# Graph network kernel: rows loaded a step sooner, iota in PSUM, and picks that end in a masked sum on VectorE

## The diff under test

The rows of codes are asked for one step sooner in SyncE's queue. The iota of pass 0's comparisons moves from bf16 in SBUF to fp32 in PSUM. The rival matmul and the maximum go: VectorE multiplies the candidates with a mask (one comparison with an iota in PSUM for each chunk) and sums them. 11 columns are picked in place of 10, in groups of 3, 3, 3, 2 in place of 4, 4, 2, and 14 are gathered.

```diff
     SLOTS = [2, 2, 2, 2, 4]
-    PK = [0, 10, 10, 0, 0]
+    PK = [0, 11, 11, 0, 0]
     NPK = max(PK)
...
     JC = C * JR
-    GRP = [(4 * i, min(4, NPK - 4 * i)) for i in range((NPK + 3) // 4)]
+    GRP = [(0, 3), (3, 3), (6, 3), (9, 2)]
     NGR = len(GRP)
     HALF = [(0, 12), (12, CH - 12)]
-    NCOL = 2 * NPK
+    NCOL = NPK
     PRIOR = [3, 3, 2, 2, 5]
...
         tabo = sb("tabo", [P, NJ * 17])
+        rsel = late[:, 0:NCH * NPK]
+        sel = shared[:, 0:NPK * JR].rearrange("p (t r) -> p t r", r=JR)
+        chosen = big2[:, 0:6 * JC].rearrange("p (g t c r) -> p g t c r", g=2, t=3, r=JR)
         w0blk = tabo[:, 0:8 * HID].rearrange("p (k h) -> p k h", h=HID)
...
+        iota_ps = PS[:, 7, P:2 * P]
+        iota_jr = PS[:, 7, 512 - JR:512]
+
         block = ctx.enter_context(nc.Block())
...
                     load(l, 0, s)
-                    if l and s >= 2:
-                        spread_rows(l, 0, s - 2)
+                    if l and s:
+                        spread_rows(l, 0, s - 1)
                     if s >= LAG:
...
                         if l:
-                            if s >= 2:
-                                spread_rows(l, it, s - 2)
+                            if s:
+                                spread_rows(l, it, s - 1)
                             else:
-                                spread_rows(l, it - 1, s + S - 2)
+                                spread_rows(l, it - 1, S - 1)
                         if s >= LAG:
...
                 if l:
-                    for s in (S - 2, S - 1):
-                        spread_rows(l, IT - 1, s)
+                    spread_rows(l, IT - 1, S - 1)
                 for s in range(S - LAG, S):
...
             pool.tensor_copy(identb[:, :], ident[:, :])
-            pool.tensor_copy(identh[:, :], ident[:, :])
-            pool.tensor_copy(iota_q[:, :], iota_f[:, :]).then_inc(ev["pool_consts"], 1)
+            pool.tensor_copy(identh[:, :], ident[:, :]).then_inc(ev["pool_consts"], 1)
             pool.wait_ge(ev["order_known"], 1)
...
                                     for k in range(2):
-                                        pe.matmul(o, poneh[0:NQ, m, c], tparts[0:NQ, k, m * JC:m * JC + JC],
-                                                  start=m == 0 and k == 0, stop=False)
-                                last = pe.matmul(o, poneh[0:JR, BK, c], rival[0:JR, :], start=False, stop=True)
+                                        last = pe.matmul(o, poneh[0:NQ, m, c], tparts[0:NQ, k, m * JC:m * JC + JC],
+                                                         start=m == 0 and k == 0, stop=m == BK - 1 and k == 1)
                             last.then_inc(picks, 1)
...
                         for m in range(BK):
-                            act.activation(pdist[:, m, :], code[:, 0:NPK * P], ACT.Abs, bias=negbank[:, m:m + 1])
-                        act.activation(pdist[:, BK, :], code[:, NPK * P:2 * NPK * P], ACT.Abs,
-                                       bias=negbank[:, 0:1]).then_inc(rows_used, 1)
+                            last = act.activation(pdist[:, m, :], code[:, 0:NPK * P], ACT.Abs, bias=negbank[:, m:m + 1])
+                        last.then_inc(rows_used, 1)
                         act.drain()
...
-            for c in range(C):
-                dve.tensor_scalar(rival[:, JR * c:JR * c + JR], ident[:, 0:JR], -1.0, BIG, ALU.add, ALU.mult)
-            dve.drain()
-
             for h in range(2):
...
             dve.tensor_tensor(BASE[Q, :], PSF[0:NQ, 0:NF], X[Q, :], ALU.add).then_inc(ev["root_used"], 1)
+            dve.tensor_copy(iota_ps, iota_f[:, :])
             pair = image[Q, :].rearrange("p (r c) -> p r c", c=2 * C)
...
                 h = late[:, nk:2 * nk].rearrange("p (k t) -> p k t", t=NPK)
-                codes = flat_h.rearrange("p (k d t) -> p k d t", d=2, t=NPK)
+                codes = flat_h[:, 0:nk].rearrange("p (k t) -> p k t", t=NPK)
...
                 whole(h, f, JR)
-                dve.scalar_tensor_tensor(codes[:, :, 0, :], h, float(P), g, ALU.mult, ALU.add)
-                then(dve.scalar_tensor_tensor(codes[:, :, 1, :], h, -float(JR), f, ALU.mult, ALU.add))
+                then(dve.scalar_tensor_tensor(codes, h, float(P), g, ALU.mult, ALU.add))
+                then(dve.scalar_tensor_tensor(g, h, -float(JR), f, ALU.mult, ALU.add))
                 dve.drain()
...
                             dve.wait_ge(hist_done, it * S + (s + 1))
-                            dve.tensor_tensor(ohq[:, :, :], bc_r(iota_q[:, 0:NQ], CH), bc_c(dq[:, k], NQ), ALU.is_equal)
-                            dve.tensor_tensor(ohr[:, :, :], bc_r(iota_q[:, 0:NJ], CH), bc_c(dr[:, k], NJ),
+                            dve.tensor_tensor(ohq[:, :, :], bc_r(iota_ps[:, 0:NQ], CH), bc_c(dq[:, k], NQ), ALU.is_equal)
+                            dve.tensor_tensor(ohr[:, :, :], bc_r(iota_ps[:, 0:NJ], CH), bc_c(dr[:, k], NJ),
                                               ALU.is_equal).then_inc(ohr_built, 1)
...
                 y = PICKED.index(l)
+                then(dve.tensor_copy(iota_jr, iota_f[:, 0:JR]))
+
+                def pick_sum(s, i):
+                    t0, w = GRP[i]
+                    return dve.tensor_reduce(gatv(s, l)[:, CH - n + t0:CH - n + t0 + w, :], chosen[:, i % 2, 0:w], AXX, ALU.add)
+
                 with dve.Fori(0, IT) as it:
...
                         chunk_in(l, it, s)
+                        r = rsel[:, bass.ds(it * (S * NPK) + NPK * s, NPK)]
+                        then(dve.tensor_tensor(sel, bc_r(iota_jr, NPK), bc_c(r, JR), ALU.is_equal))
+                        dve.drain()
                         for i, (t0, w) in enumerate(GRP):
...
                             b = 4 * (i % 2)
-                            dve.tensor_reduce(gatv(s, l)[:, CH - n + t0:CH - n + t0 + w, :],
-                                              PS[:, b:b + w, 0:JC].rearrange("p t (c r) -> p t c r", r=JR),
-                                              AXX, ALU.max).then_inc(picks_free, 1)
+                            dve.tensor_tensor(chosen[:, i % 2, 0:w], PS[:, b:b + w, 0:JC].rearrange("p t (c r) -> p t c r", r=JR),
+                                              sel[:, t0:t0 + w].unsqueeze(2).to_broadcast([P, w, C, JR]), ALU.mult
+                                              ).then_inc(picks_free, 1)
+                            if i:
+                                pick_sum(s, i - 1)
+                            dve.drain()
+                        pick_sum(s, NGR - 1)
                         dve.drain()
```

More of the change, by code:

```diff
@@ L163, in build_gnn @@
         words = wide[:, 0:TILES].bitcast(I32)
-        flat_h = wide[:, CH * P:CH * P + NCOL * NCH // 2].bitcast(F16)
+        flat_h = wide[:, CH * P:CH * P + (NCOL * NCH + 1) // 2].bitcast(F16)
         flip_b = wide[:, CH * P:CH * P + CH * P // 2].bitcast(BF16)
@@ L185, in build_gnn @@
         hot = sb("hot", [P, 2 * CH * P], F32R)
-        poneh = hot[:, 0:(BK + 1) * NPK * P].rearrange("p (m n) -> p m n", m=BK + 1)
+        poneh = hot[:, 0:BK * NPK * P].rearrange("p (m n) -> p m n", m=BK)
         oneh = hot[:, :].rearrange("p (h n) -> p h n", h=2)
-        rival = sb("rival", [P, JC], F32R)
         tparts = sb("tparts", [P, 2, NF], F32R)
@@ L204, in build_gnn @@
         tri = sb("tri", [P, P])
-        iota_q = sb("iota_q", [P, P], BF16)
         iota_f = sb("iota_f", [P, P])
@@ L235, in build_gnn @@
         dist = big1[:, :].bitcast(BF16).rearrange("p (h n) -> p h n", h=2)
-        pdist = big1[:, 0:(BK + 1) * NPK * P // 2].bitcast(BF16).rearrange("p (m n) -> p m n", m=BK + 1)
+        pdist = big1[:, 0:BK * NPK * P // 2].bitcast(BF16).rearrange("p (m n) -> p m n", m=BK)
         X = sb("X", [P, NF])
```

## What the kernel has to compute

```python
# pass 0 (L0): weights made from edge_attr
messages = einsum('ei,eio->eo', x[src], (relu(edge_attr @ W1 + b1) @ W2 + b2).reshape(-1, 16, 16))
out = segment_sum(messages, dst) + x @ root
# passes 1 and 2 (L1), each: gather rows of a table, weight them, sum by target
msg = xw[row] * norm[:, None];  out = segment_sum(msg, col)
# pass 3 (L2): one of 230 relation matrices for each edge, then a norm and a tanh of each message
msg_tan = einsum('ei,eio->eo', h_tan[src], rel_weight[etype]) + rel_emb[etype]
# pass 4 (L3): one of 90 relation matrices for each edge
msg = einsum('ei,eio->eo', h[src], W_rel[rel_type]) * e;  out = segment_sum(msg, dst)
```

## Baseline

| | us |
|---|---|
| time, median of 3 runs (19934.92 to 19940.91) | 19938.73 |
| the profiled execution's own time | 19959.89 |
| its span | 19958.1 |

### One profiled run, no edit

How to read it: one execution, slowest core, us unless ns; L and a number is a source line. 1 busy time by engine, 2 the same in 40 slices (tenths; PEclk the granted TensorE clock), 3 DMA queues, 4 the chain that set the end, 5 groups by cost and what they waited for, 6 DMA issues and landing times.

```text
span 19958.1 us, 173433 instructions
## 1 busy us (share of the span) xinstructions
PE 11664.7 (58%) x54473; PEld 9449.1 (47%) x54473; DVE 10337.2 (52%) x11022; ACT 6711.3 (34%) x5442; POOL 13459.0 (67%) x13642
## 2 busy tenths in 40 slices
PE   5666666666999977999963333333333233333332
PEld 4555555554777766777743333333333233333332
DVE  6666666663333332333335555555555466666664
ACT  1111111113555644665533333333333122222221
POOL 6777777776666656666656555555555577777776
PEclk8888888887999998999986666666666555555555
DMA  1111111111222111222211111111111122222221
GB/s 31 26 25 25 25 25 25 25 24 37 47 47 48 47 38 40 47 47 47 48 38 29 31 31 30 31 31 32 30 30 31 32 47 45 47 47 45 47 47 33
DMA packets 820175, 725.19 MB, mean 36 GB/s; under 512 B 440043, under 2 KB 738619, under 8 KB 819369
## 3 DMA queue, kind: packets, MB, share of 16 engines
q1 hardware_dynamic: 384006, 583.04, 8.8%
q0 software_dynamic: 436000, 140.61, 8.3%
HBM read 556.23 MB, written 166.38 MB: 36 GB/s over the span
## 4 chain that ended last, share of the span: by engine, by line
POOL 35%; PE 30%; issue 12%; DVE 8%; DVEq 6%; ACTq 4%; DMA 3%; ACT 2%; SPq 1%; POOLq 0%
POOL deep L569 32%; PE PS L724 21%; PE PS L726 5%; PE PS L783 4%; DVEq L926 4%; DVE big L1132 3%; DMA wide<-edge_types 3%; POOL deep L578 2%; ACTq L884 2%; ACT deep L892 2%; ACTq L894 2%; DVE deep L1281 1%; DVEq L1104 1%; DVEq L1137 1%; DVE acc L1103 1%
## 5 line engine op out<-in xcount | busy, mean ns | idle before, releaser
L569 POOL DMA_INDIRECT deep<-table,idx x13125 | 12977.6, 989 | 6031.2 <-issue 3894.4
L724 PE MATMUL PS<-tparts,hot 125*128 125x400 f32 x20000 | 4346.4, 359 | 441.6 <-DVE deep L1281 268.9
L1132 DVE TENSOR_TENSOR big<-PS,deep 128x768 f32<-128x768 f32 (+4 forms) x2750 | 2986.1, 1086 | 2814.2 <-PE PS L783 2223.5
L724 PEld LDWEIGHTS PS<-tparts,hot 125*128 125x128 f32 x20000 | 3501.6, 189 | 949.9 <-issue 614.7
L783 PE MATMUL PS<-wx,hot 115*128 115x272 f32 x12500 | 1937.1, 318 | 3173.0 <-ACT hot L901 2950.9
L783 PEld LDWEIGHTS PS<-wx,hot 115*128 115x128 f32 x12500 | 1830.2, 215 | 3279.8 <-issue 2977.1
L783 PE MATMUL PS<-w,hot 90*128 90x256 f32 x6250 | 1517.2, 428 | 2651.5 <-DVE big L1132 2448.0
L892 ACT ACTIVATE deep<-wide,negrel 128x3200 bf16<-128x3200 bf16 x375 | 1096.8, 2956 | 5567.5 <-DMA wide<-edge_types 5567.2
L1281 DVE TENSOR_REDUCE deep<-PS 128x64 f32<-128x1600 f32 x750 | 1160.5, 1547 | 3456.1 <-PE PS L726 3456.1
L685 PE MATMUL PS<-w0b_sb,big 128*128 128x256 f32 x6250 | 1946.8, 463 | 1419.4 <-DVE big L1132 1381.2
L783 PEld LDWEIGHTS PS<-w,hot 90*128 90x128 f32 x6250 | 1370.3, 326 | 2798.2 <-DVE big L1132 2605.2
(11 more groups left out here) (268 smaller groups left out, 5884.8 us busy)
## 6 DMA issues: line engine op xcount, KB each, us to landing
deep<-table,idx POOLq DMA_INDIRECT x13125, 2.4
wide<-edge_types SPq DMA_DIRECT2D x250, 800.0 KB, 4.2
wide<-pick_codes SPq DMA_DIRECT2D x250, 640.0 KB, 3.8
running<-msg SPq DMA_DIRECT2D x250, 212.5 KB, 2.0
running<-msg SPq DMA_DIRECT2D x250, 200.0 KB, 1.9
running<-msg SPq DMA_DIRECT2D x125, 400.0 KB, 2.5
wide<-in_edge_attr SPq DMA_DIRECT2D x125, 200.0 KB
idx<-in_src SPq DMA_DIRECT2D x625, 12.5 KB
```

The costliest lines, as they stand in the source:

```text
L569: pool.indirect_dma_start(g[:, j, 0:GW[l]], None, tab_dram[l][:, :], bass.IndirectOffsetOnAxis(ap=idx[:, s, j:j + 1], axis=0)).then_inc(ga ...
L724: pe.matmul(o, poneh[0:NQ, m, c], tparts[0:NQ, k, m * JC:m * JC + JC], start=m == 0 and k == 0, stop=False)
L1132: dve.tensor_tensor(products(j), matv(l, j, n), xs, ALU.mult).then_inc(mats_free, 1)
```

## Forecast, written ahead of the run

The prediction took GpSimd's gathers as the bound in the first stage and, after the change, in relation stage 3, and TensorE in the pick passes. Savings of 510 + 1200 + 575 = 2285 us gave 17650 us, range 17350 to 18150.

## On the chip

Change in run time: -12.8%.

The kernel takes 17388.13 us (median; 17383.89 to 17396.09) against 19939.63 us before, timed on the same chip: 2551 us less, a ratio of 0.8721 with a 95% interval of 0.8711 to 0.8730.

The account below looks back on a forecast made before the run.

Parts of the forecast that it names:

- Pass 0: the gathers stretched beside the comparisons: First stage: with the iota in PSUM no gather stretches; 31.2 us a chunk in place of 35.3, 510 us less.
- Pass 3: rows asked for too late: Relation stage 3: rows asked a chunk sooner make GpSimd's 31.2 us the bound against 40.9; about 1200 us less.
- The 30 us that I gave the rest of the loop: Relation stage 3: with rows asked sooner, the loop would take 30 us, below GpSimd's 31.2 us.
- Passes 1 and 2: the step that failed in size: Pick passes: TensorE stays the bound, 19.2 us a chunk against 21.5; 575 us less.
- The mis-sized term: Pick passes, TensorE: eight table matmuls take 1.67 us of a 2.05 us column; eleven columns make 18.4 to 20.1 us.
- a narrow fit: Pick passes: GpSimd's 14 gathers take 17.5 us a chunk and fit narrowly, as does VectorE's 15 to 16 us.
- the pause of 1.3 us a chunk: Pick passes: TensorE's wait for VectorE to free the banks, about 1.3 us a chunk, goes with four evenly alternating groups.
- The way to slower: Pick passes: TensorE at its lower clock, 35 us a chunk, kernel 21600 us; chance of slower 0.05.

## Looking back

### Why the prediction was right, and where its terms were off

**Main cause.** The change takes away, in four of five passes, what kept the kernel above the pace of GpSimd's gathers, one each 1.25 us (0.94 and a pause of 0.30). A chunk now takes 31.65, 17.58, 17.59, 31.58 and 31.80 us, where the gathers alone (25, 14, 14, 25, 25 of them) need 31.2, 17.5, 17.5, 31.2 and 31.2. The chain that ended last is 97% gathers and their pauses (in 1000 us of the second pick pass 99.9%, where before it was 95% TensorE's matmuls). With one picked column fewer, and so one gather more, a chunk of the pick passes took 1.3 to 1.4 us more, although TensorE and VectorE had less to do. The forecast was 17650 us, from 2285 us saved; 2551 us were saved. What I said would be removed was removed, but in the pick passes the bound afterwards is GpSimd and not TensorE as I had it. That the sum came out closer than its worst term is in part luck: two terms were 62 and 78 us too large, the third 400 us too small.

**Pass 0: the gathers stretched beside the comparisons.** I said that only the gathers beside the two comparisons with both inputs in SBUF stretch, and that this stops when one input comes from PSUM. Forecast 510 us less, measured 448. The mechanism held: with the iota in PSUM the comparisons take the same 3.40 and 2.75 us and the gathers beside them 0.94 us in place of 4.03 and 2.37. With a fp32 iota in SBUF in the changed kernel, all of it came back (a gather of 3.08 us, the pass at 4372.6 us against 4372.5 before the change). The Trainium skill, page "SBUF — State Buffer", section "SBUF: two separate sides", says that VectorE and GpSimd share one pair of SBUF ports, and that a VectorE instruction with two SBUF inputs holds it for its whole length, where it starts first, against a GpSimd instruction that reads SBUF; by that rule the place of the operand decides, and the trace agrees (4.03 and 3.08 us with both inputs in SBUF, 0.94 with one in PSUM). The term was 62 us too large because I put the pass at 31.2 us a chunk, and it came to 31.65: shorter operations of VectorE with both inputs in SBUF are left. A gather beside the 0.91 us addition of the bias term and the scan behind it takes 1.58 us, and the mean gather of this pass is 962 ns, 18 ns above the plain 944: over 25 gathers the 0.45 us that I missed.

**Pass 3: rows asked for too late.** I said that the codes' rows, asked for a chunk sooner, would be there in time and leave GpSimd's gathers as the bound. Forecast 1200 us less, measured 1122. With that edit alone on the old kernel the pass took 3923.7 us against 5037.9 and the kernel 18820.85 us; with it taken back from the new one, the pass took 5036.7. The size was a little off because I took 40.9 us a chunk for a pass that ran at 40.63, and again 31.2 for the floor that is 31.58. The 30 us that I gave the rest of the loop stayed untested: VectorE now waits 9.15 us for the chunk's last gather.

**Passes 1 and 2: the step that failed in size.** I made TensorE the bound after the change too, with eleven columns of 1.67 to 1.83 us. Forecast 575 us less for both, measured 975 (21.52 to 17.58 us a chunk, where I said 19.2). The mis-sized term is the column on TensorE: I read 1.67 us for eight table matmuls, from the first one's start to the rival's start. That stretch already holds part of the hand-over to the rival's matmul (the ninth, which subtracted 1e38 from the wrong candidates). Without it, 88 matmuls ran in 16.29 us, 1.48 us a column. A column of nine at 2.04 us thus paid 0.56 us for the ninth, three times the 0.185 us of another. So TensorE fell below the gathers' 17.5 us, and they, which I had called a narrow fit, became the bound. VectorE, for which I had 15 to 16 us, was busy 13.5 us a chunk. The parts of the 3.94 us: four smaller groups alone on the old kernel, with the rival's matmul kept, brought 21.52 to 20.37 us; ten columns without that matmul and with the earlier rows took 18.9 us, already at the pace of 15 gathers; the eleventh column, which saves a gather, brought the last 1.3 to 1.4 us. How the middle 1.4 to 1.5 us divide between the matmul and the rows was not measured.

**What I said of waits there was half right.** I expected the pause of 1.3 us a chunk to go. With the four smaller groups alone it did; in the changed kernel TensorE again stands about 1.3 us a chunk, now because VectorE waits for the chunk's last gather. It costs nothing: the chain that ended last there is gathers and their pauses alone.

**What I left out: the rows also serve the pick passes.** I credited the earlier rows to pass 3 alone. On the old kernel that is so (2668 us a pass with or without). In the changed kernel, with the rows late again, passes 1 and 2 took 2324 and 2325 us in place of 2180: 18.75 us a chunk, about 145 us for each pass, with TensorE waiting for ScalarE's one-hots up to 3.4 us and running its next matmuls at its lower clock: of the 1.17 us more a chunk some 0.76 are longer matmuls and 0.44 more waiting. Of the 1410 us that taking the rows back cost, 1121 are pass 3 and 288 are these two. The edits do not add up: this one is worth 1120 us alone and 1410 us with the rest.

**The way to slower** was TensorE at its lower clock in the pick passes, 21600 us. The granted clock was 1.00 there, as before, so it did not come. With ten columns, where TensorE waits up to 6.6 us, it was 0.91 to 0.92, and the chunk stayed at the gathers' pace; with the rows late again it was 0.95 to 0.96, and there TensorE's matmuls were 48% of the chain that ended last. In that run a wait of 2.96 us was followed by the lower clock; the waits of about 1.3 us in a chunk of the changed kernel were not.

### What to carry to other kernels

Write down for each stage the floor of every engine, and price a change by the next floor above zero gain, not by what it removes: here the edits to unlike stages all ended on the same 1.25 us a gather. Where GpSimd issues the gathers, keep one input of VectorE's long two-input operations in PSUM, even a constant. A broadcast that depends on a chunk's end belongs in the queue as early as its buffer allows; whether that pays shows only at the new pace, so test it again after each other gain.

### What the runs showed that I had not expected

- One matmul of another shape (25 rows of weights in place of 125) between runs of eight cost 0.56 us of TensorE's time a column, where one of the eight costs 0.185 us. Weight loads were idle 0.27 us before it and 0.20 us after it. Whether its number of rows does it, or something else about it, no run tells.
- The stretch is not a fixed time. A gather that started 0.20 us into a comparison of 3.41 us took 4.03 us, one that started 1.14 us into one of 3.40 us took 3.08 us: both ended about 0.8 us after the comparison.
